# Latent denominators of two query blocks in four inverted by VectorE, x tiles turned in halves, and front weights asked for at the fourth tile

### What does this kernel compute?

```python
xn = layernorm(x)                                   # x: 2048 x 1024 per core
# latent attention: kv_c, q_c are low-rank projections
kv_c = rmsnorm(xn @ W_kv) * g_kv                    # 1024 -> 256
q_c = xn @ W_q                                      # 1024 -> 512
k = concat(heads(kv_c @ W_kdec), rope(heads(xn @ W_krope)))    # 64 + 32 per head
q = concat(heads(q_c @ W_qdec), rope(heads(q_c @ W_qrope)))
v = heads(kv_c @ W_vdec)
s = softmax(causal(q @ k.T / sqrt(96))) @ v         # 16 heads, 2048 x 2048
s = heads_joined(s) @ W_o
# network: 2 layers, each
#   window-512 attention (8 heads of 64, l2-normed q and k, rotary), + x
#   shift, layernorm, h @ w1 (1024 -> 2 * 2730), a * gelu(g), @ w2, + x
g = silu(network(xn))
out = x + s * g
```

### Which lines change?

ScalarE's two functions for the denominator are replaced for query blocks 0 and 2 of each latent head by two VectorE reciprocals of 256 columns. The turning of a tile becomes two steps of four matmuls, each with one bank of its own and copied out by one engine. Five of the front's weights are asked for after the fourth x tile in place of the seventh, and layer 0's qkv weights after the key norms of block 1 in place of the fourteenth tile. Some costs and ranks of the plan change: a narrow matmul counts as 230 columns, x loads rank earlier, the front's later steps rank 6 earlier, and layer 0's y loads stand behind the key norms of block 3.

```diff
+BY_DVE = (0, 2)
+PACE = 3
...
 def mm_cost(cols, n=1):
-    return n * max(cols, 110) / 512 * 0.2155 + 0.015
+    return n * max(cols, 230) / 512 * 0.2155 + 0.015
...
-        add("sp", "ldx", t, cost=0.4, rank=r - 30, mb=0.5)
+        add("sp", "ldx", t, cost=0.4, rank=r - 60, mb=0.5)
...
-            add("pe", "tp", t, cost=mm_cost(128, 8), rank=r - 20, gets=(("tp", t), 2, [0, 2, 4, 6]))
-            add("act", "te", t, 0, cost=0.6, rank=r - 20, frees=[("tp", t)])
-            add("dve", "te", t, 1, cost=0.7, rank=r - 20, frees=[("tp", t)])
+            for hf in range(2):
+                add("pe", "tp", t, hf, cost=0.36, rank=r - 5, gets=(("tp", t, hf), 1, EVERY))
+                add("dve" if hf else "act", "te", t, hf, cost=0.7 if hf else 0.6, rank=r - 20, frees=[("tp", t, hf)])
...
-        r = 28.0 + b * 32.0
+        r = 22.0 + b * 32.0
...
-            add("sp", "ldy", l, t, cost=0.4, rank=rr - 10, mb=0.5)
+            add("sp", "ldy", l, t, cost=0.4, rank=rr - 10, mb=0.5, behind=[("nmx", 3, "k")] if l == 0 else ())
...
-                add("act", "ml", h, qb, cost=2 * act_cost(512), rank=rh + qb * 0.4 + 0.2)
+                if qb in BY_DVE:
+                    for hf in range(2):
+                        add("dve", "mi", h, qb, hf, cost=2.2, rank=rh + qb * 0.4 + 0.2)
+                else:
+                    add("act", "ml", h, qb, cost=2 * act_cost(512), rank=rh + qb * 0.4 + 0.2)
...
         if kind == "tp":
-            t, = key
+            t, hf = key
             L.wait_ge("xb", t)
             L.wait_ge("ceye")
-            L.take(("tp", t))
-            for c in range(8):
-                i_ = e.matmul(bank(("tp", t), 128, c * 128), xb[:, (t % 2) * 1024 + c * 128:(t % 2) * 1024 + c * 128 + 128],
-                              eye[:, :], start=True, stop=True)
-            i_.then_inc(*L.sig("tp", t))
+            L.take(("tp", t, hf))
+            for c in range(4):
+                o = (t % 2) * 1024 + hf * 512 + c * 128
+                i_ = e.matmul(bank(("tp", t, hf), 128, c * 128), xb[:, o:o + 128], eye[:, :], start=True, stop=True)
+            i_.then_inc(*L.sig("tp", t, hf))
...
+        elif kind == "mi":
+            h, qb, hf = key
+            l, hh = half_of(h)
+            r0 = (h % 2) * 64
+            nn = h * 4 + qb
+            L.wait_ge("mp", h, qb, LAST_J[qb])
+            if nn >= 2:
+                L.wait_ge("mo", (nn - 2) // 4, (nn - 2) % 4)
+            o = nn % 2 * 512 + hf * 256
+            e.reciprocal(out=FF[l]["mr"][r0:r0 + 64, o:o + 256],
+                         in_=bank(("mpt", h, qb), 256, hf * 256, rows=(64 - r0, 128 - r0))).then_inc(*L.sig("mi", h, qb, hf))
...
-            L.wait_ge("ml", h, qb)
+            if qb in BY_DVE:
+                L.wait_ge("mi", h, qb, 0)
+                L.wait_ge("mi", h, qb, 1)
+            else:
+                L.wait_ge("ml", h, qb)
...
             if k not in ("kv", "q"):
-                L.wait_ge("xb", 6)
+                L.wait_ge("xb", PACE)
...
-                L.wait_ge("xb", 13)
+                L.wait_ge("nmx", 1, "k")
                 L.wait_ge("stb2")
```

More of the change, by code:

```diff
@@ L86, in nothing @@
         return self
-    matmul = activation = copy = tensor_copy = tensor_tensor = tensor_scalar = nothing
+    reciprocal = matmul = activation = copy = tensor_copy = tensor_tensor = tensor_scalar = nothing
     scalar_tensor_tensor = bn_stats = bn_aggr = memset = reduce_max = nothing
@@ L1068, in vector_step @@
                 if t - 2 < BY_PE:
-                    L.wait_ge("tp", t - 2)
+                    L.wait_ge("tp", t - 2, 0)
+                    L.wait_ge("tp", t - 2, 1)
                 else:
@@ L1091, in vector_step @@
             t, hf = key
-            L.wait_ge("tp", t)
+            L.wait_ge("tp", t, hf)
             if t == 0:
@@ L1095, in vector_step @@
             e.tensor_copy(out=vap(HT[0], 4 * hf * HC + 16 + t * 128, [(HC, 4), (1, 128)]),
-                   in_=vap(P, L.bank(("tp", t)) * 512 + hf * 512, [(128, 4), (1, 128)])).then_inc(*L.sig("te", t, hf))
+                   in_=vap(P, L.bank(("tp", t, hf)) * 512, [(128, 4), (1, 128)])).then_inc(*L.sig("te", t, hf))
         elif kind == "qce":
```

### What does the profiler show before the change?

One profiled execution on the slowest core, in us unless ns is written; L12 is line 12 of the kernel. 1 busy time (PEld: TensorE's weight loads), 2 busy tenths in 40 slices (PEclk: granted clock), 3 DMA queues, 4 the chain that ended last, 5 costly groups with the idle time before them and its releaser, 6 DMA issues.

```text
span 1975.1 us, 27685 instructions; the slowest of 8 cores (1952.2 to 1975.1 us)
## 1 busy us (share of the span) xinstructions
PE 1845.1 (93%) x8543; PEld 796.5 (40%) x8714; DVE 811.5 (41%) x1437; ACT 977.1 (49%) x1415; POOL 465.2 (24%) x575
## 2 busy tenths in 40 slices
PE   3889999997999899999999999998999899999999
PEld 2334333332444344444444433333444344444443
DVE  5745467885522222222222278776422222122223
ACT  2546557776211787611378656665222887112211
POOL 1436563331322000011000153432222000110133
PEclk9989999997999999999999999997999999999999
DMA  6974431439998344445254232339998231663563
GB/s 150 209 152 128 147 89 56 110 86 175 183 202 139 73 110 121 119 77 79 41 129 116 71 104 81 108 105 182 184 184 126 65 106 42 146 120 75 152 211 128
DMA packets 166945, 241.20 MB, mean 122 GB/s; under 512 B 79962, under 2 KB 96874, under 8 KB 166676
## 3 DMA queue, kind: packets, MB, share of 16 engines
q1 hardware_dynamic: 127636, 166.01, 29.5%
q0 software_dynamic: 39168, 73.42, 24.7%
HBM read 239.35 MB, written 60.83 MB: 152 GB/s over the span
## 4 chain that ended last, share of the span: by engine, by line
PE 79%; DVE 5%; DMA 5%; ACT 4%; issue 4%; SPq 1%; POOL 1%; DVEq 0%; ACTq 0%; POOLq 0%
PE P L989 27%; PE P L1004 15%; PE P L1019 6%; PE P L1033 5%; PE P L894 5%; PE P L947 3%; PE P L1043 3%; PE P L964 3%; PE P L935 2%; PE P L976 2%; PE P L830 2%; PE P L852 1%; DMA hA<-nb 1%; DMA hB<-nb 1%; ACT mT L1542 1%
## 5 line engine op out<-in xcount | busy, mean ns | idle before, releaser
L1530 ACT ACTIVATE gl<-P,cols 128x512 bf16<-128x512 f32 (+1 forms) x176 | 120.9, 687 | 477.8 <-PE P L989 461.1
L1542 ACT ACTIVATE mT<-P,negc 128x1024 bf16<-128x1024 f32 (+1 forms) x320 | 301.6, 983 | 74.9 <-PE P L1019 72.6
L989 PE MATMUL P<-hA,w 128*128 128x512 bf16 x1348 | 299.8, 382 | 9.8 <-DVE yt L1234 5.1
L989 PE MATMUL P<-hB,w 128*128 128x512 bf16 x1347 | 297.3, 380 | 5.1 <-ACT gl L1530 1.9
L1004 PE MATMUL P<-w,mida 128*128 128x512 bf16 x1000 | 244.8, 379 | 2.4 <-DVE midb L1289 1.1
L1694 POOL DMA_DIRECT2D w<-w x176 | 94.0, 540 | 558.7 <-PE P L989 499.2
L1289 DVE SCALAR_TENSOR_TENSOR mida<-P,cols,gl 128x512 bf16<-128x512 f32 x128 | 96.0, 750 | 312.0 <-ACT gl L1530 312.0
L989 PEld LDWEIGHTS P<-hA,w 128*128 128x128 bf16 x1376 | 134.9, 98 | 173.8 <-issue 14.8
L989 PEld LDWEIGHTS P<-hB,w 128*128 128x128 bf16 x1376 | 134.3, 98 | 167.5 <-issue 6.9
L1480 ACT ACTIVATE pT<-P,lgt 128x1024 bf16<-128x1024 f32 (+1 forms) x224 | 171.6, 792 | 55.9 <-PE P L947 36.5
L1019 PE MATMUL P<-qh,kh 96*128 96x512 bf16 (+3 forms) x640 | 162.3, 347 | 11.8 <-ACT mT L1542 10.9
(11 more groups left out here) (167 smaller groups left out, 2235.1 us busy)
## 6 DMA issues: line engine op xcount, KB each, us to landing
w<-w POOLq DMA_DIRECT2D x220, 256.0 KB, 6.9
yw<-y_h SPq DMA_DIRECT2D x24, 512.0 KB, 3.8
y_h<-yw SPq DMA_DIRECT2D x24, 512.0 KB, 2.7
y_h<-yt SPq DMA_DIRECT2D x18, 512.0 KB, 3.1
xs<-x SPq DMA_DIRECT2D x16, 512.0 KB, 7.3
y_h<-ytx SPq DMA_DIRECT2D x14, 512.0 KB, 4.5
vh<-v_h SPq DMA_DIRECT2D x9, 768.0 KB, 7.4
v_h<-vs SPq DMA_DIRECT2D x16, 384.0 KB, 4.0
```

Source lines behind the costliest of these rows:

```text
L989: i_ = e.matmul(bank((kind, l, hh, m, sp)), FF[l]["w1"][:, n * 2048 + c * 256 + o:n * 2048 + c * 256 + o + 128], hcol(HT[1 - l], c, hh * 1 ...
L1530: e.activation(out=FF[l]["gl"][0:rows[1] - rows[0], n * 512:n * 512 + 512], in_=bank(tile, rows=rows), func=AF.Gelu, bias=lcol(l, "b1g", m ...
L1542: e.activation(out=FF[l]["mT"][:, n * 1024 + lo:n * 1024 + hi], in_=bank(("ms", h, qb, j), hi - lo, lo), func=AF.Exp, bias=negc[:, h:h + 1 ...
```

### How fast was the old version?

| | |
|---|---|
| time, median of 3 (lowest to highest) | 1975.85 us (1972.88 to 2005.52) |
| the profiled execution: its time, its span | 1976.62 us, 1975.1 us |
| spans of the 8 cores | 1952.2 to 1975.1 us |
| TensorE matmul busy | 1845.1 us, 93% |
| ScalarE busy | 977.1 us, 49% |
| VectorE busy | 811.5 us, 41% |
| GpSimd busy | 465.2 us, 24% |
| TensorE's share of the chain of waits | 79% |

### What was expected?

The prediction took TensorE to bound the kernel almost everywhere, so only its idle time could be won: 6 us in the front plus 3 in the latent stages, 9 off 1975.85, about 1967 us, range 1950 to 1984.

### What happened to the run time?

Run time went up by 1.2%.

The changed kernel took 1999.61 us (median of 5, 1995.62 to 2000.82), beside 1975.85 us before: a ratio of 1.0124 with an interval of 1.0108 to 1.0140, so it is slower by 24 us. The forecast was 1967 us, with 1950 to 1984 as its range. In some executions of every kernel the cores of one die show a lower granted clock and take longer; all ratios here leave these out, the medians do not.

A forecast was written before the change was run, and what follows sets the result against it.

The forecast's parts named there:

- 6 from the front: Front: TensorE's 16.9 us idle between 45 and 150 us is within reach; 6 us won in sum.
- its slower case: Latent blocks: half inversions hold mask or sum banks, some 1 us in each of 32; no front gain; about 2005 us.
- the load of the krope weights comes about 10 us earlier, worth 5 us: Front: weights asked for three x tiles earlier, but x tiles 7 to 15 share the wire, so 5 us counted.
- the qkv weights go back behind that traffic, worth perhaps 1 us: Front: the qkv weights step back behind x tiles 7 to 15 and the krope load, perhaps 1 us.
- the latent stages win 3 us: Latent attention: 39 us off ScalarE shortens only TensorE's 15.4 us idle, 3 us counted, since other matmuls fill most gaps.
- at 4.4 us a block VectorE's inversions cost no time unless masks queue behind them: Latent attention: 32 inversions add 141 us to VectorE's 143, half of 580, costing no time unless masks queue.

### Why was the prediction wrong?

The forecast was 9 us faster: 6 from the front (all work before layer 0's qkv projections), 3 from the latent stages. The kernel became 24 us slower. The prediction had no term for a costlier narrow matmul in the plan, which brought some 20 of these 24 us, and it counted a gain in the front, which ended 7.7 us later.

- **Main cause, a line put at nothing.** With a narrow matmul counted as 110 columns again in the plan's costs, and everything else of the change kept, the kernel took 1975.09 us, 0.26% above before instead of 1.24%. That number is in no instruction; it changes the plan, and through it the order of every engine and the banks. Alone in the old kernel it cost 9 us (1983.92 us). In the changed kernel it cost more: on seven of eight cores TensorE waits once 10 to 16 us (4.5 on the eighth) at the start of layer 1's feed-forward, because VectorE and GpSimd stand before the scaling of the last block's turned columns, which waits for four late transposes (31.0 us from the first of them to the scaling on one core, 15.3 before). With only those scaling steps moved back the kernel took 1985.70 us, 14 less, and the 40 us around that wait were busy 39.65. The prediction gave this line no cost of its own and no reason for that; it named a reordered plan only inside its slower case, as a missing gain in the front.
- **The step: the load of the krope weights comes about 10 us earlier, worth 5 us.** The load did come earlier, by 13.5 to 18.1 us on the eight cores, and TensorE's wait for it, 1.8 to 4.2 us on seven of them before, was gone. By 150 us TensorE had been busy 117.0 us in the mean of the cores, against 104.7: 12 us, not 5, of which 3.9 in the first 45 us, where the prediction saw little. Which part of the change brought the rest of it (the earlier weights, the turning in halves or the x loads) no run separates.
- **The step: the qkv weights go back behind that traffic, worth perhaps 1 us.** This is the term of the sum that failed, in sign and in size. Layer 0's qkv weights, 6 MB in one piece, left at 140 to 144 us instead of 101 to 109. Stores asked for behind them took 21 us to land, six buffers filled, and TensorE stood 16.5 to 19.3 us and restarted at the lower clock. The front ended 7.7 us later than before, not 6 earlier. With the same load spread over later steps the front took 205.3 us instead of 220.8, and the kernel 1984.01 us. With the old wait put back and the load at its new place in GpSimd's queue it left at 131 to 137 us and stalled TensorE just as long at other work (1995.31 us). In the kernel before, stores behind the load took 20 to 26 us as well, but TensorE was busy 9.9 us or more of each 10 from 110 to 130 us: the load in one piece is old, and what is new is that TensorE has nothing left to do beside it. Whether the load's later place or the faster front took that work away is open.
- **The step: the latent stages win 3 us.** For layer 0's latent stage that is what came, 478.7 us after 481.6, of which TensorE's idle time gave 1.1 (7.8 to 6.7 us). The 15.4 us of idle time that the prediction started from were read on one core, whose trace lacks 171 matmuls; the six cores with all of them show 7.7 to 9.8. Alone the reciprocals made no measurable difference (1972.83 us beside 1975.25), though they took 39 us off ScalarE.
- **The step: at 4.4 us a block VectorE's inversions cost no time unless masks queue behind them.** The price was too high, 2 times 1.75 us were measured, and the conclusion held: TensorE's waits for VectorE's latent masks were 3.4 us in sum. So the slower case that the prediction thought strongest, 32 waits of 1 us, did not happen; that the measured time, 1999.61 us, lies close to its 2005 us is chance.

Not settled: moving the scaling steps back and spreading the load gave 14 us each, and they were not tried together. Nor was it tried what makes the last transposes slow. That weight loads from GpSimd's queue fell on them (the DMA share is 1.27 from 1415 to 1420 us on one core) is read from one trace. The wait showed on all eight cores of every run that had both 230 columns and reciprocals and kept the scaling steps in their place (4.5 to 15.7 us in two of them, 1.8 to 15.5 in the third), and was at most 2.9 us in every run that lacked one of the two; the two together without the rest of the change were not run. The 5 us or so at the first feed-forward go with the 230 columns too (4.7 after, 5.9 with 230 alone, 0.7 with 110), by waits too short to name.

### What carries over to other kernels?

When an order is computed from costs, a changed cost is a change to every stage: compare the orders and price the stages that were not meant to change, and change costs in a run of their own. A stage that is made faster, or a load that is moved within it, can bring a slow transfer out of the shadow of work that used to hide it, so look for large transfers in one piece ahead of small stores that hold buffers. In an engine that keeps order, put the step that waits for a slow transfer as late as its reader allows.

### What did the runs show of the hardware?

- VectorE's reciprocal of 64 by 256 float32 from PSUM took 1.75 us, 6.8 ns a column, beside 0.69 us for a product of 512 columns, 1.35 ns a column. The Trainium skill, "VectorE: DVE Perf Modes", section "First, the fixed hardware budget", says that this operation runs as an iterative divide with a repeat count of 8; the measured ratio is 5.
- A stand-still costs more than its own length. After the one of 13.4 us at layer 1's feed-forward the next ten matmuls of 512 columns started 0.43 us apart on that core, beside 0.22 before it and behind them, some 2 us more. In the mean of six cores the first 110 us of that stage had 12 us more idle time than before and a mean granted clock of 0.92 instead of 0.99.
- A 128 KB store that took 3.4 us to land in the median took 21 us behind 6 MB of weights on another queue. The kernel before shows the same, 20.3 to 25.8 us for the three stores that follow that load on each core, with no such stand-still of TensorE.
